# Attention heads in pairs on the two row halves of TensorE, four shared accumulator banks, and zero matmuls beside the values

### Which function is being tuned?

```python
q = rope(x @ Wq)                       # 16 heads x 16
c_kv = x @ Wkv_down                    # 2048 x 64
k, v = rope(c_kv @ Wk_up), c_kv @ Wv_up
scores = where(causal, -inf, einsum('bhqd,bhkd->bhqk', q, k) / 4)
x = layernorm(x + einsum('bhqk,bhkd->bhqd', softmax(scores), v))
x = layernorm(x + experts(x) + shared(x))
```

### What does the change do?

Heads go in pairs, one on partitions 0 to 63 and one on 64 to 127. A head's 48 rows of q no longer have a partner's zeros; the rows of the maxima and of ones stand behind each head's own 48 rows. Maxima and scores are issued for one half and then the other. Maxima and jobs take turns in four banks (`turn_ps`) instead of three and one; the jobs of the prologue no longer use a scores bank. Of a step's four scores, two are issued behind each half of the step's maxima instead of one behind each quarter. k's stores and the maxima's rows need twice as many transfers of half the rows. After each step's values, except a unit's last, four bf16 matmuls of a zero weight (32 columns) against the identity, 512 columns each, are added onto the same four strips of `pv_ps`.

```diff
-STACK = 2 * SPLIT
-ROWS = STACK + 2
+ROWS = SPLIT + 2
+HALF_ROWS = P // 2
-MAX_BANKS = 3
+TURN_BANKS = 4
+LAST_MAX_BANKS = TURN_BANKS - 1
...
+    for n, turn in enumerate(turns):
+        bank = n % TURN_BANKS if n < first_alone else LAST_MAX_BANKS
+        turn_bank[turn], turn_before[turn] = bank, user.get(bank)
+        user[bank] = turn
...
+    def half(par, rows=ROWS):
+        return slice(HALF_ROWS * par, HALF_ROWS * par + rows)
...
-        k_stack = sb("k_stack", [ROWS, HEADS // 2, S], F32R)
-        q_stack = sb("q_stack", [ROWS, 4, GH, CH], F32R)
+        k_stack = sb("k_stack", [P, HEADS // 2, S], F32R)
+        q_stack = sb("q_stack", [P, 4, GH // 2, CH], F32R)
...
             def store_maxima(u):
...
-                for part in range(2):
-                    act.dma_start(q_stack[STACK + part:STACK + part + 1, u % 4].rearrange("o h n -> o (h n)").bitcast(F32),
-                                  m_rows[:, u % 2, part, :].bitcast(F32)).then_inc(m_stacked, 16)
+                rows = GH * TPC // 2
+                for par in range(2):
+                    for part in range(2):
+                        at = HALF_ROWS * par + SPLIT + part
+                        act.dma_start(q_stack[at:at + 1, u % 4].rearrange("o h n -> o (h n)").bitcast(F32),
+                                     m_rows[rows * par:rows * par + rows, u % 2, part, :].bitcast(F32)).then_inc(m_stacked, 16)
...
+            def bank_free(turn):
+                before = turn_before[turn]
+                if before in max_no:
+                    pe.wait_ge(max_done, max_no[before])
+                elif before:
+                    wait_read(pe, before)
+                return bank_of(turn)
...
+            def max_pair(bank):
...
                 for tile, k0, keys, at in parts:
-                    ins = nc.tensor.matmul(max_ps[:, n % MAX_BANKS, at:at + keys], q_stack[0:STACK, u % 4, h, tile * P:(tile + 1) * P],
-                                           k_stack[0:STACK, pair, kb * CH + k0:kb * CH + k0 + keys],
+                    first = at == parts[0][3]
+                    for par in range(2):
+                        dst = bank_free(two[par]) if first else bank_of(two[par])
+                        ins = nc.tensor.matmul(dst[:, at:at + keys],
+                                               q_stack[half(par, SPLIT), u % 4, h // 2, tile * P:(tile + 1) * P],
+                                               k_stack[half(par, SPLIT), pair, kb * CH + k0:kb * CH + k0 + keys],
...
-                nc.tensor.matmul(score_bank(n)[:, off:CH], k_stack[:, 2 * g + h // 2, b * P:(b + 1) * P],
-                                 q_stack[:, u % 4, h, off:CH], start=True, stop=True).then_inc(pe_scores, 1)
+                nc.tensor.matmul(score_bank(n)[:, off:CH], k_stack[half(h % 2), 2 * g + h // 2, b * P:(b + 1) * P],
+                                 q_stack[half(h % 2), u % 4, h // 2, off:CH], start=True, stop=True).then_inc(pe_scores, 1)
...
                 last.then_inc(pe_pv, 1)
+                if b < TPC * (c + 1) - 1:
+                    for h in range(GH):
+                        nc.tensor.matmul(pv_ps[32 * h:32 * h + 32, :].rearrange("p (i k) -> p i k", i=TPC), zeros_b[:],
+                                         ident_b[:].unsqueeze(1).to_broadcast([P, TPC, P]), start=False, stop=False,
+                                         skip_group_check=True)
...
-                banks, jobs = quarters(max_at[s]), quarters(aux_at[s], 2)
-                for half in range(2):
-                    for h in (2 * half, 2 * half + 1):
-                        run_banks(banks[h])
-                        if s < NS:
-                            score_head(s, h)
+                banks, jobs = quarters(max_at[s], 2), quarters(aux_at[s], 2)
+                for pair in range(2):
+                    run_banks(banks[pair])
+                    if s < NS:
+                        score_head(s, 2 * pair)
+                        score_head(s, 2 * pair + 1)
```

More of the change, by code:

```diff
@@ L69, in max_banks @@
         c = u // UNITS_PER_CHUNK
-        return [(u, h, i, kb) for h in range(GH) for i in range(TPC) for kb in range(c)] + \
-               [(u, h, n, c) for h in range(GH) for n in range(len(SHARED_BANKS) + 1)]
+        return [(u, 2 * pair + par, i, kb) for pair in range(GH // 2) for i in range(TPC) for kb in range(c)
+                for par in range(2)] + \
+               [(u, 2 * pair + par, n, c) for pair in range(GH // 2) for n in range(len(SHARED_BANKS) + 1)
+                for par in range(2)]
     def bank_parts(bank):
@@ L162, in quarters, with mx_rows @@
         return [items[len(items) * k // n:len(items) * (k + 1) // n] for k in range(n)]
+    turns = []
+    for job in prologue:
+        if job[0] == "maxima":
+            turns += [m for m in max_at[-1] if m[0] == job[1]]
+        turns.append(job)
+    turns += [m for m in max_at[-1] if last_bank_at[m[0]] >= 0]
+    for s in range(END):
+        if s == first_step[UNITS - 1]:
+            first_alone = len(turns)
+        for banks, jobs in zip(quarters(max_at[s], 2), quarters(aux_at[s], 2)):
+            turns += banks + jobs
+    assert all(turn in aux_no for turn in turns[first_alone:])
+    turn_bank, turn_before, user = {}, {}, {}
+    for n, turn in enumerate(turns):
+        bank = n % TURN_BANKS if n < first_alone else LAST_MAX_BANKS
+        turn_bank[turn], turn_before[turn] = bank, user.get(bank)
+        user[bank] = turn
+    last_shared = [[j for j in turns[:first_alone] if j in of][-1] for of in (by_act, by_dve)]
+    def half(par, rows=ROWS):
+        return slice(HALF_ROWS * par, HALF_ROWS * par + rows)
+    def mx_rows(h):
+        return ((h % 2) * (GH // 2) + h // 2) * TPC
     kq_dram = nc.dram_tensor("kq_split", (NCH, 4, 2, 3, DH * GH, CH), F32, kind="Internal").ap()
@@ L264, in score_bank, with bank_of @@
         def score_bank(n):
-            k = (n - LAST) % (SCORE_BANKS + MAX_BANKS)
+            k = (n - LAST) % (SCORE_BANKS + LAST_MAX_BANKS)
             if n < LAST or k < SCORE_BANKS:
                 return scores[:, (n if n < LAST else LAST + k) % SCORE_BANKS]
[L269 to L276, removed]
+            return turn_ps[:, k - SCORE_BANKS]
+        def bank_of(turn):
+            return turn_ps[:, turn_bank[turn]]
         def wait_read(eng, job):
@@ L311, in load_q @@
                 m, j0 = g // 2, GH * (g % 2)
[L313 to L316, removed]
                 if u:
@@ L323, in load_q @@
                     src = kq_dram[c, 2 * m + 1, par].rearrange("copy (d j) n -> (copy d) j n", j=GH)
-                    sp.dma_start(q_stack[par * SPLIT:(par + 1) * SPLIT, u % 4, par::2, :].bitcast(F32),
-                                 src[:, j0 // 2:j0 // 2 + 2, :]).then_inc(q_stacked, 16)
+                    sp.dma_start(q_stack[half(par, SPLIT), u % 4].bitcast(F32), src[:, j0 // 2:j0 // 2 + 2, :]).then_inc(q_stacked, 16)
             def load_chunk(c):
@@ L350, in store_piece @@
                     sp.wait_ge(kq_stored[0], 16 * 6 * (piece // 2 + 1))
+                    if piece == 1:
+                        sp.wait_ge(ones_low, 2)
                     if piece > 1:
-                        sp.wait_ge(k_stacked, 16 * (piece // 2))
-                    sp.dma_start(k_stack[0:STACK, 4 * m:4 * m + 4, c * CH:(c + 1) * CH].bitcast(F32),
-                                 kq_dram[c, n - 1].rearrange("two copy (d j) n -> (two copy d) j n", j=GH)).then_inc(k_stacked, 16)
+                        sp.wait_ge(k_stacked, 32 * (piece // 2))
+                    for two in range(2):
+                        sp.dma_start(k_stack[half(two, SPLIT), 4 * m:4 * m + 4, c * CH:(c + 1) * CH].bitcast(F32),
+                                     kq_dram[c, n - 1, two].rearrange("copy (d j) n -> (copy d) j n", j=GH)).then_inc(k_stacked, 16)
                     sp.wait_ge(kq_stored[1], 16 * 6 * (piece // 2 + 1))
@@ L490, in store_maxima @@
             def store_maxima(u):
-                wait_read(act, ("maxima", u))
+                act.wait_ge(dve_read, by_dve[("maxima", u)])
                 if u:
-                    act.wait_ge(m_stacked, 32 * u)
-                for part in range(2):
-                    act.dma_start(q_stack[STACK + part:STACK + part + 1, u % 4].rearrange("o h n -> o (h n)").bitcast(F32),
-                                  m_rows[:, u % 2, part, :].bitcast(F32)).then_inc(m_stacked, 16)
+                    act.wait_ge(m_stacked, 64 * u)
+                rows = GH * TPC // 2
+                for par in range(2):
+                    for part in range(2):
+                        at = HALF_ROWS * par + SPLIT + part
+                        act.dma_start(q_stack[at:at + 1, u % 4].rearrange("o h n -> o (h n)").bitcast(F32),
+                                     m_rows[rows * par:rows * par + rows, u % 2, part, :].bitcast(F32)).then_inc(m_stacked, 16)
             def read_aux(job):
@@ L623, in run_aux @@
                     projection(job)
-            def max_bank(bank):
```

(43 more changed lines are left out.)

51 lines of the change are left out of this document (25 added, 26 removed).

### What does the profiler show before the change?

One profiled execution on the slowest core, in us unless ns is written; L12 is line 12 of the kernel. 1 busy time (PEld: TensorE's weight loads), 2 busy tenths in 40 slices (PEclk: granted clock), 3 DMA queues, 4 the chain that ended last, 5 costly groups with the idle time before them and its releaser, 6 DMA issues. The chain is left out here.

```text
span 862.0 us, 14306 instructions
## 1 busy us (share of the span) xinstructions
PE 756.0 (88%) x4309; PEld 486.1 (56%) x4310; DVE 568.0 (66%) x1374; ACT 409.4 (47%) x891; POOL 244.3 (28%) x327
## 2 busy tenths in 40 slices
PE   4679999999999999999999999992779999999930
PEld 3566665655655656566455555431469976666610
DVE  6755868688696877876778787302474456566646
ACT  2224554556555656666466666692323332222203
POOL 6326182431451043107100010102007613333323
PEclk9759999999999999999799999896599999999975
DMA  4755135150062006002500000001998323333245
GB/s 126 184 140 139 55 75 147 38 129 9 6 149 68 2 1 145 4 2 58 139 1 2 1 2 1 2 1 46 334 295 283 134 58 94 98 98 92 89 141 184
DMA packets 46667, 76.99 MB, mean 89 GB/s; under 512 B 5983, under 2 KB 27231, under 8 KB 45743
## 3 DMA queue, kind: packets, MB, share of 16 engines
q1 hardware_dynamic: 37455, 57.72, 24.9%
q0 software_dynamic: 5184, 14.72, 5.0%
q10 hardware_dynamic: 3968, 3.80, 1.3%
HBM read 42.40 MB, written 33.45 MB: 88 GB/s over the span
## 5 line engine op out<-in xcount | busy, mean ns | idle before, releaser
L543 ACT ACTIVATE probs<-scores 128x512 f32<-128x512 f32 (+3 forms) x609 | 291.3, 536 | 200.3 <-PE scores L675 183.0
L767 DVE TENSOR_REDUCE mx<-max_ps 128x1 f32<-128x512 f32 (+3 forms) x576 | 308.7, 594 | 79.1 <-PE max_ps L637 78.0
L637 PE MATMUL max_ps<-k_stack,q_stack 96*128 96x512 f32 (+3 forms) x832 | 257.8, 370 | 12.6 <-DVE mx L767 5.7
L675 PE MATMUL scores<-q_stack,k_stack 98*128 98x512 f32 (+3 forms) x609 | 235.0, 397 | 6.7 <-DMA q_stack<-m_rows 3.7
L637 PEld LDWEIGHTS max_ps<-k_stack,q_stack 96*128 96x128 f32 x832 | 151.2, 202 | 132.6 <-DVE mx L767 82.0
L695 PE MATMUL pv_ps<-probs,v_ones 128*17 128x512 f32 (+3 forms) x1280 | 152.7, 550 | 2.4 <-ACT probs L543 1.4
L675 PEld LDWEIGHTS scores<-q_stack,k_stack 98*128 98x128 f32 x609 | 118.0, 196 | 48.0 <-ACT probs L543 27.3
L450 POOL TENSOR_SCALAR_AFFINE_SELECT probs<-probs 128x512 f32<-128x512 f32 x64 | 40.6, 635 | 345.1 <-ACT probs L543 345.1
L1139 POOL DMA_INDIRECT token_y<-ys,dest x47 | 45.3, 964 | 98.5 <-DVE ys L1504 54.0
L1261 PE MATMUL gu_ps<-w_up_sb,xg_t 128*128 x188 | 67.2, 480 | 0.4 <-ACT xg_t L1198 0.3
L761 DVE TENSOR_REDUCE mx<-max_ps 128x4 f32<-128x512 f32 x64 | 44.3, 692 | 35.1 <-PE max_ps L642 33.6
(11 more groups left out here) (172 smaller groups left out, 758.8 us busy)
## 6 DMA issues: line engine op xcount, KB each, us to landing
kq_split<-kq_stage SPq DMA_DIRECT2D x96, 128.0 KB, 2.4
k_stack<-kq_split SPq DMA_DIRECT2D x8, 768.0 KB, 6.1
q_stack<-kq_split SPq DMA_DIRECT2D x32, 192.0 KB, 4.8
xg<-slot_x SPq DMA_DIRECT2D x47, 130.0 KB, 2.1
slot_x<-blank SPq DMA_DIRECT2D x11, 520.0 KB, 8.9
w_up_sb<-w_up SPq DMA_DIRECT2D x4, 1408.0 KB
w_dn_sb<-w_dn SPq DMA_DIRECT2D x4, 704.0 KB
x_raw<-xT SPq DMA_DIRECT2D x4, 512.0 KB, 5.9
```

The lines of the kernel that those rows point to most:

```text
L543: nc.scalar.activation(probs[:, s % 2, h, off:CH], score_bank(n)[:, off:CH], ACT.Exp)\
L637: ins = nc.tensor.matmul(max_ps[:, n % MAX_BANKS, at:at + keys], q_stack[0:STACK, u % 4, h, tile * P:(tile + 1) * P], k_stack[0:STACK, pai ...
L675: nc.tensor.matmul(score_bank(n)[:, off:CH], k_stack[:, 2 * g + h // 2, b * P:(b + 1) * P], q_stack[:, u % 4, h, off:CH], start=True, stop ...
L767: last = nc.vector.tensor_reduce(mx[:, u % 2, h * TPC + tile, column:column + 1], max_ps[:, n % MAX_BANKS, at:at + keys], AX.X, ALU.max)
```

### How fast was the old version?

| | before |
|---|---|
| median of 3 runs | 863.38 us |
| the profiled execution's own time / its span | 863.68 us / 862.0 us |
| TensorE matmul busy | 756.0 us (88%) |
| TensorE weight loads busy | 486.1 us (56%) |
| VectorE busy | 568.0 us (66%) |
| ScalarE busy | 409.4 us (47%) |
| mean granted TensorE clock | 0.928 of 2.4 GHz |

### What did the forecast say?

The prediction took TensorE to bound the attention steps, between about 60 and 585 us. Sum: 863 us, less 50 us in steps with maxima and 13 us in the tail, gives 800 us, range 762 to 850.

### Faster or slower?

The kernel now needs 9.2% more time.

| | before | after |
|---|---|---|
| median (10 runs each) | 864.61 us | 949.39 us (936.14 to 964.57) |
| ratio after / before, 95% interval | | 1.0917, [1.0851, 1.0983] |
| profiled execution / its span | 863.68 / 862.0 us | 955.8 / 954.1 us |
| TensorE matmul busy | 756.0 us | 800.6 us |
| VectorE busy | 568.0 us | 563.7 us |

What follows compares the result with a forecast made beforehand.

Steps and rivals of the forecast that it cites:

- The saving of 63 us: Attention: 12% of 440 us with maxima, 50 us, and 13 us in the tail without maxima, taken off 863 us.
- the added row copies: Added row copies, like split loads, were held to be off the path, with no time in the sum.
- Halves work side by side as the column strips do: Attention's scores and maxima: two row halves of the array run side by side, as the values' column strips do.
- the 0.28 us that the sum used: Time per pair of score or maxima matmuls in a step; four pairs make 1.1 us.
- the 0.26 us that two weight loads were to need at least: Lower bound per pair of matmuls: each member loads its own weights, 0.13 us each.
- TensorE bounds the step (four scores and about four maxima), so 3.1 us become 2.8: Late chunks' attention steps: 3.1 us of TensorE work falls to 2.6 us, 2.8 us a step with some waits.
- The 12% taken from 440 us: Saving on the 440 us of attention steps with maxima, 50 us.
- In the tail without maxima 85 us become 72: End of attention: ScalarE takes over as the limit with 62 us of work, so 85 us becomes 72 us.
- The strongest way to the other side is the lower clock, some 900 us: TensorE, now with pauses, falls to 1.2 GHz for part of the steps: about 900 us; slower by over 1%: 0.13.
- Zero matmuls cost 36 us: Milder miss: halves don't overlap, and the zero matmuls behind the values cost 0.25 x 144 = 36 us for nothing.

Runs made afterwards that it cites:

- run 975: Kernel after with its four zero matmuls moved from behind the values to ahead of a step's fourth score: shortest time 975.15 us, median 1,010.26 us.

### Why was the prediction wrong, and what the time went into?

The prediction was 800 us, faster, with 762 to 850; the kernel became slower, 949 us. Two steps failed. The saving of 63 us that pairs of heads were to bring, 50 us in the steps with maxima and 13 us behind them, did not come: with two transfers of maxima's rows in the place of four, the kernel with pairs took 899 us, still 3.8% more than before, and on full arrays with the same zero matmuls 897 us. And the added row copies, put at nothing, cost 50 us.

These copies are the main cause, the largest single part of the 85 us: the maxima's rows of a unit (a chunk of queries with four heads, 16 in all) are copied by four transfers instead of two, and it is ScalarE that issues them. In the kernel after they hold its queue for 2.6 us or more at every unit, against 1.2 us before; no exp runs, no scores bank comes free, TensorE stands still (2.48 us at one such place, 0.90 us with two transfers), and behind that place the granted clock falls to 0.50 for 20 us and more. With two transfers in the place of four, and nothing else changed, the kernel took 899.13 us instead of 949.39 us and the mean granted clock of the profiled execution was 0.887 instead of 0.833.

How the 85 us add up, in runs by their medians and in this order of undoing (four transfers on full arrays, and pairs with two transfers but no zero matmuls, were not run, so another order might share them out differently): the order in pairs and the four shared banks, on full arrays and without zero matmuls, 866 to 874 us, 8 us, little more than noise; the zero matmuls on full arrays, 874 to 897 us, 23 us; the halves with two transfers, 897 to 899 us, nothing that can be told from noise; the two further transfers, 899 to 949 us, 50 us (the kernel before took 863 to 866 us beside the different runs, which leaves the sum 2 us short). Of these 50, the longer issue itself can explain 16 x (2.62 - 1.07) = 25 us at most; the rest went with the clock. That time follows the clock shows also without any edit: in twelve runs of the kernel after (the ten and two more) the mean granted clock lay between 0.82 (964.57 us) and 0.86 (936.14 us), 28 us for 0.04. That is in itself no proof of which causes which. The order of events shows in the matched stretches, 0.50 after the long stall and 1.00 after the short one, and in the count over the units from the fifth on: the clock fell within 9 us behind ten of twelve issues in the kernel after, and behind two of twelve in the kernel with two transfers.

Point by point:

- "Halves work side by side as the column strips do": right. Pairs start 0.23 us apart. That is less than the 0.28 us that the sum used, and less than the 0.26 us that two weight loads were to need at least: the 0.13 us a load had been 21.2 us of busy time over 165 loads, whose records overlap (192 ns is the mean of one).
- "TensorE bounds the step (four scores and about four maxima), so 3.1 us become 2.8": wrong, and the first step that failed. (The 12% taken from 440 us is that of 3.2 us; from the sum's own 3.1 us it is 10%, 43 us.) At the high clock a step of the kernel after was 2.93 us at 406 to 409 us, and the last chunk of 64 steps took 188 us with pairs and two transfers, before 186 us. Of what pairing saved in streaming, part came back as waits: scores waited for exps 27.3 us in weight loads over the run before, 29.0 us on full arrays with the new order, 66.6 us with pairs and two transfers, 82.6 us in the kernel after. Part came back as a change of shape: from a half-height score to the values, on all 128 rows, 0.43 us (408.56 to 408.99) where the kernel before, with scores on 98 rows, had 0.32 us (301.71 to 302.03). The Trainium skill, "TensorEngine Tiling (Array Packing)", Key Properties, says that changing the tiling mode drains TensorE. The trace agrees in that the changes take longer, 0.1 us at the high clock and, in a kernel with a tiny full-height matmul put between the members of each pair, 0.72 against 0.43 us at the low one; a drain itself no record shows. Attention goes in four chunks of queries: on full arrays the two middle ones took 130 and 169 us at clocks of 0.99 and 1.00; with halves and two transfers 139 and 165 us at 0.88 and 0.98. So where the clock was nearly the same, pairs gained 4 us in a chunk of 169 us, and where it was lower they lost 9.
- "In the tail without maxima 85 us become 72": wrong. The 85 us read as the tail, 500 to 585 us, still had maxima until 546 us in the kernel before. Without maxima attention ran for 42 us there, with ScalarE busy for 34.5 us, and for 42 us with pairs and two transfers: nothing of the 13 us came.
- "Added row copies are off the path": wrong, and the second step that failed: a term put at nothing without a reason measured 50 us. The prediction does not ask which engine issues the transfers and what that engine does meanwhile. It did not turn the sign, as without it the kernel is still 34 us slower than before.
- "The strongest way to the other side is the lower clock, some 900 us": the clock did fall with the pauses, to 0.833 from 0.928, against a chance of 0.13 for the slower side and with a time 49 us too small. It named the effect but not where it came from: about half of the time at the lower clock (an estimated 227 us of the attention steps, 105 us with two transfers) went with the stalls that came once a unit. The Trainium skill, "TensorE: Matmul & The Clock Gate", HAM oscillation, describes a matmul kernel in which waits for transfers throttle the array, so that the next group of matmuls starts at the lower clock. The trace agrees in kind, with a wait for an exp: 0.50 between 420 and 440 us behind the wait of 2.48 us. Even with two transfers the clock is lower than on full arrays, 0.887 against 0.934, most in the first chunk with 0.74 against 0.88; what of the halves does this is not shown.
- "Zero matmuls cost 36 us": 23 us on full arrays, where the clock was high anyway and they brought nothing. On halves with four transfers the kernel took 941 us without them and 949 us with them, a difference within the noise, at clocks of 0.804 and 0.833; with three times as many it was 0.914 and 963 us. They raised the clock, at no profit.

Not settled: why pairs that save 0.9 us of streaming a step (eight starts 0.235 us apart become four 0.23 us apart) gain so little even at the high clock; the waits and the change of shape are read from traces, and no run removes them. Moving the values ahead of the fourth score, so that it is not queued behind the wait for a scores bank, made the kernel slower (970 us), so that loop, undone in this way, is not the answer; more scores banks were not tried. Nor is it shown why zero matmuls moved into that wait made the kernel slower (four: 1,010 us at 0.777, the shortest run 975 us at 0.825; eight: 992 us at 0.846).

### What carries over to other kernels?

When a change splits a transfer in two, ask which engine issues it and what waits for that engine: two more issues on ScalarE's queue, 1.5 us at each of 16 units, cost 50 us here. Putting the two partitions into one strided transfer gave that back. And before making matmuls shorter, look at what would then stop TensorE: a pause of 2.5 us was followed by more than 20 us at half the clock, and work that computes nothing, put in to fill pauses, did not pay in any of the five kernels that can be set beside one without it (949, 963, 1,010 and 992 us beside 941 us; 897 us beside 874 us). And an engine that is busy for nearly all of a stretch is not thereby the only limit: halving the streaming of its score and maxima matmuls brought 4 us of 169 where the clock held.

### What did the runs show of the hardware that was not expected?

- Issuing one transfer of a 4 KB row takes ScalarE's queue 0.63 us (median of 64 in the kernel after); one that writes two such rows on two partitions 0.52 us (median of 32), although it moves twice as much, and one of a single 8 KB row 0.59 us (median of 32 in the kernel before). It is the count of transfers that costs here, not their bytes.
- A matmul on all 128 rows behind one on a row half did not have its weights loaded beneath it: 0.72 us from start to start at the low clock, against 0.43 us between groups of half-height ones. A tiny matmul between the members of every pair made the kernel 38% longer than the kernel after (1,309.78 us against 949.39 us).
- At the low clock TensorE's records had no gap for 20 us (20.00 of 20 us busy) and the clock stayed at 0.50. As the ends of matmuls are modelled, such records do not show how full the array was.
